# Starting TensorE's eight columns of a chunk at marks that Pool counts up between its gathers

### Which function is being tuned?

```python
def _nnconv(x, src, dst, edge_attr, ew, eb, rw, rb):          # three times
    W = (edge_attr @ ew + eb).reshape(edge_attr.shape[0], x.shape[1], rw.shape[1])
    msg = jnp.einsum('ei,eio->eo', x[src], W)
    return segment_sum(msg, dst, num_segments=x.shape[0]) + x @ rw + rb

def _L1_gnn_ref(inputs, timestamp, W, b, src, dst):           # once
    h = segment_max(inputs[src] * timestamp, dst, num_segments=inputs.shape[0])
    return h @ W.T + b
...
h = relu(_layernorm(x)); x = x + _L0_gnn_ref(h, ...)
h = relu(_layernorm(x)); x = x + _L1_gnn_ref(h, ...)
```

### What was edited?

Pool adds one to a new semaphore `s_pace` before its gathers 0, 2, 4, 6, 9, 11, 13 and 15 of each chunk. TensorE waits for these marks, one for each column: columns 4 to 7 of chunk `c1` for marks 0 to 3 that Pool counts while it gathers chunk `c1`, columns 0 to 3 of `c2` for marks 4 to 7 of the same chunk `c1`. It does so in all four edge passes. The gathers of the node stages pass no marks. The first four columns of a pass wait for no mark.

```diff
+        s_pace = sem("s_pace")
...
-        def pool_gather(name, table, width, steps, iters, ready):
+        def pool_gather(name, table, width, steps, iters, ready, paces=()):
...
                         for t in range(steps):
+                            if t in paces:
+                                e.sem_inc(s_pace.sem, 1)
                             e.indirect_dma_start(
...
+            def pe_pace(e, c, k):
+
+                gate(e, "pe", s_pace, number(c) * TP + (b_pace + k + 1))
+
             def pe_body(e, c1, c2):
                 for j in range(HEAD, HEAD + 2):
+                    pe_pace(e, c1, j - HEAD)
                     pe_step(e, c1, j)
                 pe_turn(e, c1, 0)
                 for j in range(HEAD + 2, TP - 1):
+                    pe_pace(e, c1, j - HEAD)
                     pe_step(e, c1, j)
                 pe_product(e, c1, 0)
+                pe_pace(e, c1, TP - 1 - HEAD)
                 pe_step(e, c1, TP - 1)
                 if c2 is not None:
                     pe_hots(e, c2)
                     for j in range(2):
+                        pe_pace(e, c1, TP - HEAD + j)
                         pe_step(e, c2, j)
                 pe_turn(e, c1, 1)
                 if c2 is not None:
                     for j in range(2, HEAD):
+                        pe_pace(e, c1, TP - HEAD + j)
                         pe_step(e, c2, j)
                 pe_product(e, c1, 1)
...
-            got = pool_gather(name, table, width, TG, iters, ready)
+            got = pool_gather(name, table, width, TG, iters, ready, [k * TG // TP for k in range(TP)])
...
+            bump(s_pace, CHUNKS * TP)
```

More of the change, by code:

```diff
@@ L564, in edges @@
                 c.n for c in (s_gath, s_pick, s_xt, s_xeT, s_prod, s_rowsG, s_abs))
+            b_pace = s_pace.n
             loaded = slots(sem, f"s_attr_{name}")
```

### What did one profiled run look like?

How to read it: one execution, slowest core, us unless ns; L and a number is a source line. 1 busy time by engine, 2 the same in 40 slices (tenths; PEclk the granted TensorE clock), 3 DMA queues, 4 the chain that set the end, 5 groups by cost and what they waited for, 6 DMA issues and landing times.

```text
span 12895.8 us, 151247 instructions
## 1 busy us (share of the span) xinstructions
PE 8718.4 (68%) x39122; PEld 7288.3 (57%) x39122; DVE 6696.5 (52%) x14702; ACT 5231.6 (41%) x6539; POOL 9652.8 (75%) x9520
## 2 busy tenths in 40 slices
PE   4777777776177777777737777777773666666663
PEld 3666666665066666666626666666662566655662
DVE  5566566566265665665636665665663333333332
ACT  2444444443044444444414444444442433444331
POOL 5777777777577777777757777777776777777776
PEclk8888888888588888888868888888886888888886
DMA  3333333333133333333323333333331112222221
GB/s 89 91 89 90 91 89 89 91 89 81 45 89 91 89 89 91 89 90 91 89 58 91 89 90 90 89 90 91 89 90 36 39 39 41 40 39 39 40 41 19
DMA packets 644281, 960.67 MB, mean 74 GB/s; under 512 B 214304, under 2 KB 407105, under 8 KB 643992
## 3 DMA queue, kind: packets, MB, share of 16 engines
q0 software_dynamic: 304512, 522.11, 19.3%
q1 hardware_dynamic: 339736, 438.20, 12.0%
HBM read 830.14 MB, written 129.43 MB: 74 GB/s over the span
## 4 chain that ended last, share of the span: by engine, by line
POOL 70%; issue 26%; DVE 2%; DMA 1%; PE 0%; POOLq 0%; ACT 0%; DVEq 0%; SPq 0%; ACTq 0%
POOL gathered L464 69%; POOL gathered L946 1%; DMA conv_table<-rows 0%; DVE msg L813 0%; DMA gathered<-conv_table,idx 0%; DMA conv_w<-in_conv_w 0%; DVE gathered L223 0%; DVE carry_hi L223 0%; POOLq L460 0%; DMA edge_w<-in_edge_w 0%; DMA gathered<-in_dst,idx 0%; DVE rank L922 0%; PE pY L406 0%; DVE run L837 0%; DVE tmp L223 0%
## 5 line engine op out<-in xcount | busy, mean ns | idle before, releaser
L464 POOL DMA_INDIRECT gathered<-conv_table,idx x6696 | 6955.2, 1039 | 2214.0 <-issue 2035.7
L635 PE MATMUL pY<-part,hot_key 128*128 128x400 f32 x31744 | 7744.1, 400 | 966.8 <-DVE xe L750 903.7
L635 PEld LDWEIGHTS pY<-part,hot_key 128*128 128x128 f32 x31744 | 6613.7, 216 | 1183.4 <-DVE xe L750 956.4
L223 DVE TENSOR_TENSOR gathered<-gathered,attr 128x2304 f32<-128x2304 f32 x744 | 1403.5, 1887 | 3328.5 <-DMA gathered<-conv_table,idx 3291.9
L511 ACT ACTIVATE apart<-keys,zone_lane 128x1024 f16<-128x1024 f16 x1984 | 2169.1, 1141 | 2089.7 <-PE pY L637 2053.0
L464 POOL DMA_INDIRECT gathered<-max_table,idx x2232 | 2130.3, 954 | 722.5 <-issue 679.9
L750 DVE TENSOR_REDUCE xe<-pY 128x16 f32<-128x400 f32 x3968 | 2151.5, 564 | 536.4 <-PE pY L637 447.5
L516 ACT ACTIVATE hot_key<-apart 128x1024 fp32r<-128x1024 f16 x1984 | 1972.5, 1042 | 0.0
L646 PE MATMUL pT<-ident,xe 128*80 128x128 f32 x744 | 272.8, 367 | 2174.9 <-DVE xe L750 2172.6
L720 ACT COPY gathered<-pY 128x432 f32<-128x432 f32 x1116 | 498.7, 482 | 2679.8 <-PE pY L658 2679.8
L813 DVE TENSOR_REDUCE msg<-gathered 128x288 f32<-128x2592 f32 x744 | 1560.4, 2097 | 0.2
(11 more groups left out here) (113 smaller groups left out, 900.1 us busy)
## 6 DMA issues: line engine op xcount, KB each, us to landing
keys<-key_rows SPq DMA_DIRECT2D x496, 256.0 KB, 3.6
nears<-near_rows SPq DMA_DIRECT2D x496, 256.0 KB, 4.6
gathered<-conv_table,idx POOLq DMA_INDIRECT x6696
scanned<-run SPq DMA_DIRECT2D x496, 208.0 KB, 2.0
attr<-in_attr SPq DMA_DIRECT2D x372, 104.0 KB, 2.0
gathered<-max_table,idx POOLq DMA_INDIRECT x2232
conv_table<-rows SPq DMA_DIRECT2D x42, 504.0 KB, 3.6
gathered<-scanned,idx POOLq DMA_INDIRECT x392, 2.3
```

The lines of the kernel that those rows point to most:

```text
L223: return e.tensor_tensor(out, a, b, op)
L464: e.indirect_dma_start(out=G[s][:, t, 0:width], out_offset=None, in_=table[:, :], in_offset=bass.IndirectOffsetOnAxis(ap=idx[s][:, t:t + 1 ...
L635: e.matmul(pG[bank], hot_key[s][:, z, j * P:(j + 1) * P], part[:, z * NEAR:(z + 1) * NEAR, :], start=(z == 0 and k == 0), stop=False)
```

### How long did it take before?

| | |
|---|---|
| time, median of 3 runs | 12899.06 us |
| profiled execution, own time | 12897.75 us |
| span of the profile | 12895.8 us |
| Pool busy | 9652.8 us (75%) |
| TensorE matmul busy | 8718.4 us (68%) |
| VectorE busy | 6696.5 us (52%) |
| ScalarE busy | 5231.6 us (41%) |
| chain that ended last | Pool 70%, issue 26%, VectorE 2%, DMA 1% |
| granted TensorE clock, mean | 0.825 of full speed |

### What was predicted before the run?

The prediction took Pool to bound the edge passes at 24.2 us a chunk, priced the increments at nothing and added 0.1 us in each of 372 chunks, 37 us, for the product's phase: 12936 us, range 12850 to 13130 us.

### What happened to the run time?

The edit hardly moved the run time (+0.2%).

| | before | after |
|---|---|---|
| median of 32 runs | 12899.18 us (12893.84 to 12904.1) | 12924.99 us (12917.44 to 12929.07) |
| ratio | | 1.002 (95% interval 1.0014 to 1.0025) |
| profiled execution, own time | 12897.75 us | 12959.07 us |
| Pool busy | 9652.8 us | 9710.8 us |
| granted TensorE clock, mean | 0.825 | 0.849 |

The changed kernel is 26 us slower. Its profiled execution is 34 us longer than its own median; in it every plain gather takes 3 ns more (1.251 us from start to start instead of 1.248, x 8928 = 27 us).

A forecast was written before the change was run, and what follows sets the result against it.

The forecast's parts named there:

- within 0.2%: Whole kernel: outcome class for a time within 0.2% of the kernel before; chance 0.30.
- slower by over 0.2%: Whole kernel: outcome class for a time slower by over 0.2%; chance 0.50, the likeliest.
- Pool bounds the passes and its increments are free: Edge passes: Pool's gathers never wait for TensorE, 24.2 us a chunk; eight added increments per chunk priced at nothing.
- What moves is the phase of the large product against the gathers, and the old phase was a favourable one: VectorE's large product in each chunk: now starts 0.17 us after a gather's start, leaving the next gather little wait.
- The product will come after the pick of column 5, which waits for mark 1, 2.50 + 2.56 us into every chunk: Each chunk: product starts at 5.06 us plus some latency, against a gather start at 5.0 us.
- 0.1 us more in each of 372 chunks, 37 us: Pool's gathers: likeliest loss from the moved phase, 0.1 us a chunk; half a gather's shift costs up to 0.6, 220 us.
- The other side, a product that starts nearer to the gather's start and saves 56 us: Each chunk: the 1.36 us shrinks by 0.15 us in 372 chunks, giving 12843 us; faster by over 0.2%, chance 0.20.

### Why was the prediction right in its number and wrong in its route?

The forecast was 12936 us with a range of 12850 to 13130, slower as the likeliest outcome; 12925 us was measured. (A gather is one of Pool's 18 indirect DMAs of a chunk; the large product is VectorE's 128x2304 multiplication of the gathered rows with the edge attributes.) The measured 0.2% lies on the very line between the forecast's classes "within 0.2%" and "slower by over 0.2%", and the number was met by luck, as the fourth point says. The main cause of the 26 us: in every sixth chunk of the convolutions one wait, the one for mark 3 before TensorE's column 7, holds TensorE for about 7 us, SyncE's key loads of that chunk go out 2 us late and hold back the packets of its last gathers, and the large product that waits for these falls on a worse phase of Pool's next gathers. With that wait alone the kernel took 12948.74 us against 12922.73 before, 26 us more; with the waits of columns 4 to 6 alone, 1 us more (interval across zero).

- **Pool bounds the passes and its increments are free.** Right. With all marks counted and none waited for, the ratio was 1.0001 (0.9992 to 1.001), and Pool's idle time is 2214.0 us before and 2215.7 us after.
- **What moves is the phase of the large product against the gathers, and the old phase was a favourable one.** Right, and the term that matters. Chunks take 24.2 us where the product starts 0.15 us after a gather has begun, 25.03 us where it starts 1 us after; Pool loses what the product has left to run when a gather begins. The Trainium skill, page "SBUF — State Buffer", section "A bandwidth-pool intuition that's wrong", says why: GpSimd (Pool here) can't write a DMA's descriptors until VectorE releases the port that the two share. The trace agrees: the product ended at 1204.69, and the gather begun at 1203.21 ended 0.82 us after that, its usual 0.94 less 0.12.
- **The product will come after the pick of column 5, which waits for mark 1, 2.50 + 2.56 us into every chunk.** This is the step that failed. It took a mark to be counted when the gather behind it begins. Pool's sequencer counts it 15 to 17 us, eleven or twelve gathers, earlier (mark 1 by 15.4 us): a mark seen at 1204.0 us stands before a gather that begins at 1221.07. So in the convolutions every wait over 1 us fell in one chunk of six, and the product still waited for the landing of its gathers, at 1.33 to 1.45 us, in five chunks of six. The Trainium skill gives GpSimd's queue as 8 deep (page "Advanced Engine Details and Errata", section "Engine Queue Depths"); the trace shows twelve gathers between the sequencer and the engine here, and goes before it.
- **0.1 us more in each of 372 chunks, 37 us.** The sum came near by luck, from too many chunks at too small a price. It is about 0.31 us in 60 chunks and 0.07 us in the 60 ahead of them, 23 us, by another mechanism than the one forecast.
- **What the forecast had no term for.** Three things in a row. Pool's sequencer stops for 13 us once in six chunks, between marks 2 and 3; it does so with the marks alone as well, and harms nothing there, for the twelve gathers queued ahead of it cover it; three were left when it ended. The waits hand that stop on to TensorE: columns 7, 0 and 1 come late, the picks and VectorE's steps behind them too, ScalarE frees the key buffers about 2 us later, and SyncE issues the 512 KB of key loads at 20.5 us into the chunk instead of 18.3. These loads then meet the last gathers, which land up to 1.5 us later, and the product with them (1.91 us into the next chunk on average, instead of 1.44). With the changed kernel's key loads left out the same holds cost 8 us instead of 26, and the product stood at 1.43 us; with the key loads made later in the kernel before, without any marks, 122 us were lost and the product stood at 3.0 us. The two transfers meet on the DMA engines: while key loads move, the gathers' packets start at a third of their usual rate; in the last 2 us of a held chunk 31 packets of the gathers start, in that of the other chunks 84 to 89, and the product starts about 1 us after the last key packet has ended.
- **The other side, a product that starts nearer to the gather's start and saves 56 us.** It didn't occur: the landing set the product's start as before, and that phase lay within 0.2 us of the best one already. Its 12843 us also lay outside the stated range, whose lower end was 12850.

What stays open: what the sequencer does in its 13 us every 108 gathers (the trace has no packet of the instruction queues between 281 and 3210 us, while 20 of the stops lie there, so it does not fetch instructions by them); the last 8 us of the kernel without key loads, of which 5 are in the held chunks; and what the holds cost in the maximum pass, some 6 us with the wait of column 7 alone.

### What carries over to other kernels?

A semaphore increment that stands by itself between Pool's gathers was a mark of what the sequencer had issued, not of what Pool had done. Look in the trace at how far it runs ahead before you pace by it; it can come early, and now and then late. Pacing by a completion (`then_inc` on the work) was not tried here. Where one engine's operation locks another out, look at the phase between the two in the timeline and price a shift with a sawtooth; a delay of 2 us in a transfer that nobody waits for moved it here. And ask of each new wait what it makes the waiting engine inherit: here a stop that the gather queue had absorbed for the whole kernel.

### What did the runs show of the hardware that was not expected?

- Pool's sequencer ran eleven or twelve gathers (15 to 17 us) ahead of the gathers of the convolutions, and stopped for 12.8 to 13.3 us every 108 gathers of the edge passes, in kernels with and without anyone waiting for it.
- While SyncE's 512 KB of key loads moved, the packets of Pool's gathers came at a third of their rate, about 8 in a microsecond instead of 24.
- Executions fall on two levels of Pool's plain gather, 1.248 and 1.251 us, 27 us over the kernel: all runs of the kernel before in one job took 12918 to 12926 us, in the other 12895 to 12904, and in the first job the profiled executions of two other kernels fell on the lower level (12899.5 and 12895.02 us). A difference of 0.2% can only be read inside one job.
- With the pacing the granted TensorE clock rose in the maximum pass from 0.80 to 0.89 of full speed (a window of 1000 us: busy us of VectorE, ScalarE and Pool on the gathered rows, then the clock, a mean over stretches at 2.4 and at 1.2 GHz; the kernel before first). It was worth nothing, since TensorE isn't what the pass waits for: Pool's busy time in the window stays at 758 us.

```profile
10000.00:11000.00 1000.00, 20.70 (x44) 0.00 (x0) 758.00 (x795) 0.80 0.21 40
```

```profile
10000.00:11000.00 1000.00, 20.48 (x44) 0.00 (x0) 758.83 (x792) 0.89 0.21 40
```
